# Second attention in 128x1024 pieces, and the layer norm of layer 1 without the reload of its last slab

## The diff under test

In the second attention, loads of G1 and X1 and stores of the output move 128x1024 elements instead of 128x512, in rings of four buffers; the load of piece w+2 stands ahead of the store of piece w. VectorE still works on 128x512 halves. The probability tiles P1 are a plain list of 16.
In the layer norm, the last 512 columns are not loaded from DRAM again: VectorE norms them from the io buffer that holds them, into xl, which is transposed and stored from there; io is free for its next load only after that. The fourth quarter's load, norm and store have 512 columns. The stores of XT1 move from the layer norm to the third slab of the W_base matmul.

```diff
--- before.py
+++ after.py
...
-NP1 = 24
+NO = 4 * NT
...
             m3 = Mem(nc, c3)
-            x1q = [m3.sb(f"x1q{i}", [128, 1024], F32) for i in range(4)]
+            x1q = [m3.sb(f"x1q{i}", [128, 1024 if i < 3 else 512], F32) for i in range(4)]
             xn1 = [m3.sb(f"xn1{i}", [128, 1024], BF16) for i in range(4)]
+            xl = [m3.sb(f"xl{i}", [128, 512], BF16) for i in range(2)]
             gwa = m3.sb("gwa", [128, NCH, 72], BF16)
             gl = m3.sb("gl", [128, 6, 32], F32)
             gs = m3.sb("gs", [128, 4, 4], F32)
             hm = [m3.sb(f"hm{i}", [128, 4, 8, 8], BF16) for i in range(2)]
-        g1 = [m.sb(f"g1{i}", [128, 512], F32) for i in range(4)]
-        xo = [m.sb(f"xo{i}", [128, 512], F32) for i in range(4)]
-        P1 = [m.sb(f"P1_{i}", [128, 512], BF16) for i in range(16, NP1)]
-        m.sb("pad1", [128, 4096], BF16)
-        P1 = [m.sb(f"P1_{i}", [128, 512], BF16) for i in range(16)] + P1
+        g1 = [m.sb(f"g1{i}", [128, 1024], F32) for i in range(4)]
+        xo = [m.sb(f"xo{i}", [128, 1024], F32) for i in range(4)]
+        P1 = [m.sb(f"P1_{i}", [128, 512], BF16) for i in range(NKT)]
         qp = [m.sb(f"qp{i}", [128, 8, 512], BF16) for i in range(2)]
         psU = [m.ps(f"psU{i}", [128, 512]) for i in range(4)]
         with contextlib.ExitStack() as c4:
...
-        def att_tile(n):
-
-            h, qb, j, dsl = n // 32, (n // 8) % NQB, (n % 8) // 2, n % 2
-            r, c = (4 * qb + j) * 128, h * 1024 + dsl * 512
-            return slice(r, r + 128), slice(c, c + 512)
+        def att_rows(w):
+
+            return slice((w % NT) * 128, (w % NT + 1) * 128), slice((w // NT) * 1024, (w // NT + 1) * 1024)
...
                 on.wait_ge(l_norm_v, 2 * (k // 4) + k % 4 + 1)
             else:
                 on.wait_ge(l_norm_s, 2 * (k // 4) + k % 4 - 1)
+            if k % 4 == 3:
+                on.wait_ge(l_last, k // 4 + 1)
...
                     tt, q = k // 4, k % 4
-                    for sl in (2 * q, 2 * q + 1):
+                    cols = 1024 if q < 3 else 512
+                    for sl in (2 * q, 2 * q + 1)[:cols // 512]:
                         d = sl * NT + tt
                         on.wait_ge(x1_out[d % 3], 16 * (d // 3 + 1))
                     if k >= 4:
                         norm_wait(on, k - 4)
-                    g.dma_start(out=x1q[q][:], in_=dram["X1"][tt * 128:(tt + 1) * 128, q * 1024:(q + 1) * 1024]
+                    g.dma_start(out=x1q[q][:, 0:cols],
+                                in_=dram["X1"][tt * 128:(tt + 1) * 128, q * 1024:q * 1024 + cols]
                                 ).then_inc(x1q_in[q], 16)
                 on.wait_ge(mm_done, NT * 16)
...
                         on.wait_ge(d_st, d - 2)
+                    if d - 3 >= 7 * NT:
+                        on.wait_ge(l_last, d - 3 - 7 * NT + 1)
                     s.dma_start(out=io[d % 3][:], in_=dram["G"][r, c]).then_inc(g_in[d % 3], 16)
                     on.wait_ge(d_add, d - 1)
                     s.dma_start(out=xio[d % 2][:], in_=dram["x0"][r, c]).then_inc(x_in[d % 2], 16)
                 def store_xn1(tt):
                     for q in range(4):
+                        cols = 1024 if q < 3 else 512
                         norm_wait(on, 4 * tt + q)
-                        s.dma_start(out=dram["XN1"][tt * 128:(tt + 1) * 128, q * 1024:(q + 1) * 1024],
-                                    in_=xn1[q][:]).then_inc(xn1_out[q], 16)
+                        s.dma_start(out=dram["XN1"][tt * 128:(tt + 1) * 128, q * 1024:q * 1024 + cols],
+                                    in_=xn1[q][:, 0:cols]).then_inc(xn1_out[q], 16)
+                    s.dma_start(out=dram["XN1"][tt * 128:(tt + 1) * 128, 7 * 512:8 * 512],
+                                in_=xl[tt % 2][:]).then_inc(xl_out[tt % 2], 16)
...
                 load_d(0)
                 load_d(1)
-                for d in range(NU + 3):
+                for d in range(NU + 2):
                     i = d - 7 * NT
...
                         r, c = tile(d)
                         on.wait_ge(d_add, d + 1)
                         s.dma_start(out=dram["X1"][r, c], in_=io[d % 3][:]).then_inc(x1_out[d % 3], 16)
-                    if 3 <= i < NT + 3:
-                        store_xt1(i - 3)
                 on.wait_ge(d_add, NU)
...
                         on.wait_ge(g_mul, d)
                         s.dma_start(out=vb[:], in_=dram["vscr"][:, :].rearrange("h d -> (h d)")[c]
                                     .partition_broadcast(128)).then_inc(vb_in, 16)
+                    if 2 * NT <= d < 3 * NT:
+                        store_xt1(d - 2 * NT)
                     on.wait_ge(g_mul, d + 1)
                     s.dma_start(out=dram["G1"][r, c], in_=io[d % 3][:]).then_inc(g1_out[d % 3], 16)
-                def load_o(n):
-                    r, c = att_tile(n)
-                    on.wait_ge(out_done[n % 4], 16 * (n // 4))
-                    s.dma_start(out=g1[n % 4][:], in_=dram["G1"][r, c]).then_inc(g1_in[n % 4], 16)
-                    on.wait_ge(o_add, n - 3)
-                    s.dma_start(out=xo[n % 4][:], in_=dram["X1"][r, c]).then_inc(xo_in[n % 4], 16)
+                def load_o(w):
+                    r, c = att_rows(w)
+                    on.wait_ge(out_done[w % 4], 16 * (w // 4))
+                    s.dma_start(out=g1[w % 4][:], in_=dram["G1"][r, c]).then_inc(g1_in[w % 4], 16)
+                    on.wait_ge(o_add, 2 * (w - 3))
+                    s.dma_start(out=xo[w % 4][:], in_=dram["X1"][r, c]).then_inc(xo_in[w % 4], 16)
                 on.wait_ge(mm_done, 3 * NU)
                 all_out(on, g1_out, NU)
-                for n in range(3):
-                    load_o(n)
-                for n in range(NU):
-                    if n + 3 < NU:
-                        load_o(n + 3)
-                    r, c = att_tile(n)
-                    on.wait_ge(o_add, n + 1)
-                    s.dma_start(out=dram["out"][r, c], in_=g1[n % 4][:]).then_inc(out_done[n % 4], 16)
-                all_out(on, out_done, NU)
+                for w in range(3):
+                    load_o(w)
+                for w in range(NO):
+                    if 1 <= w and w + 2 < NO:
+                        load_o(w + 2)
+                    r, c = att_rows(w)
+                    on.wait_ge(o_add, 2 * w + 2)
+                    s.dma_start(out=dram["out"][r, c], in_=g1[w % 4][:]).then_inc(out_done[w % 4], 16)
+                all_out(on, out_done, NO)
...
                         on.wait_ge(l_ev, k - 1)
                         for c in range(8):
-                            mm = t.transpose(psX[k % 2][:, c * 128:(c + 1) * 128],
-                                             xn1[q][:, c * 128:(c + 1) * 128], ident_b[:])
+                            src = (xn1[q][:, c * 128:(c + 1) * 128] if 8 * q + c < 28
+                                   else xl[tt % 2][:, (c - 4) * 128:(c - 3) * 128])
+                            mm = t.transpose(psX[k % 2][:, c * 128:(c + 1) * 128], src, ident_b[:])
                         mm.then_inc(l_tr, 1)
...
-                            sc.activation(xn1[q][:], x1q[q][:], AF.Identity, bias=lns[:, i - 1, 2:3],
-                                          scale=lns[:, i - 1, 1:2]).then_inc(l_norm_s, 1)
+                            cols = 1024 if q < 3 else 512
+                            sc.activation(xn1[q][:, 0:cols], x1q[q][:, 0:cols], AF.Identity,
+                                          bias=lns[:, i - 1, 2:3], scale=lns[:, i - 1, 1:2]).then_inc(l_norm_s, 1)
...
                             norm(tt - 1)
                         rstd(tt)
+                        on.wait_ge(l_stat, 3 * tt + 2)
+                        on.wait_ge(l_tr, 4 * (tt - 1))
+                        on.wait_ge(xl_out[tt % 2], 16 * (tt // 2))
+                        v.tensor_scalar(xl[tt % 2][:], io[d % 3][:], mv[:, tt, 0:1], lns[:, tt, 1:2],
+                                        OP.subtract, OP.mult).then_inc(l_last, 1)
                 norm(NT - 1)
...
                         on.wait_ge(av1_mm, n + 1)
-                        on.wait_ge(g1_in[n % 4], 16 * (n // 4 + 1))
-                        v.tensor_mul(g1[n % 4][:], psU[n % 4][:], g1[n % 4][:]).then_inc(o_mul, 1)
-                        on.wait_ge(xo_in[n % 4], 16 * (n // 4 + 1))
+                        w, cols = n // 2, slice(n % 2 * 512, n % 2 * 512 + 512)
+                        on.wait_ge(g1_in[w % 4], 16 * (w // 4 + 1))
+                        v.tensor_mul(g1[w % 4][:, cols], psU[n % 4][:], g1[w % 4][:, cols]).then_inc(o_mul, 1)
+                        on.wait_ge(xo_in[w % 4], 16 * (w // 4 + 1))
                         on.wait_ge(o_mul, n + 1)
-                        v.tensor_add(g1[n % 4][:], g1[n % 4][:], xo[n % 4][:]).then_inc(o_add, 1)
+                        v.tensor_add(g1[w % 4][:, cols], g1[w % 4][:, cols], xo[w % 4][:, cols]).then_inc(o_add, 1)
```

(10 more changed lines are left out.)

## The computation

```python
xn = layernorm(x)                                  # x: [2048, 4096] per core
Q, K, V = xn * q_bind, xn * k_bind, xn * v_bind    # 4 heads of 1024
attn = where(causal, sigmoid(4 * scale * Q @ K.T), 0)
s = attn @ V
g = silu(xn @ W_base.T + moe_lora(xn))
out = x + s * g
```

## The kernel as it stood

| what | value |
|---|---|
| time, median of 3 runs | 5457.61 us (5441.91 to 5494.35) |
| the profiled execution's own time | 5484.29 us |
| its span on the slowest core | 5482.6 us |
| TensorE matmul, busy | 4905.8 us (89%) |
| VectorE, busy | 1529.5 us (28%) |
| ScalarE, busy | 1381.6 us (25%) |
| GpSimd, busy | 141.1 us (3%) |
| moved by DMA | 666.11 MB, mean 121 GB/s |
| chain that ended last | PE 49%, DMA 13%, the sync engine's queue 2% |

### Profiler output for the unedited kernel

One profiled execution on the slowest core, in us unless ns is written; L12 is line 12 of the kernel. 1 busy time (PEld: TensorE's weight loads), 2 busy tenths in 40 slices (PEclk: granted clock), 3 DMA queues, 4 the chain that ended last, 5 costly groups with the idle time before them and its releaser, 6 DMA issues.

```text
span 5482.6 us, 75721 instructions; the slowest of 8 cores (5408.4 to 5482.6 us)
## 1 busy us (share of the span) xinstructions
PE 4905.8 (89%) x27348; PEld 2407.4 (44%) x27348; DVE 1529.5 (28%) x4049; ACT 1381.6 (25%) x2847; POOL 141.1 (3%) x151
## 2 busy tenths in 40 slices
PE   3688999999999599999999999976999999986687
PEld 2444555555555344444444444434444444332233
DVE  4434544555555200000022233332000000133233
ACT  3467655555555300000000000043000000010111
POOL 0000000000000000000000000011000000000000
PEclk8789999999999899999999999988999999997889
DMA  7454555555554432233576766699443333355655
GB/s 160 115 87 93 101 101 96 99 101 100 103 101 91 98 81 68 70 84 86 142 174 152 159 149 155 148 299 245 83 86 70 68 70 70 112 171 172 188 156 156
DMA packets 643515, 666.11 MB, mean 121 GB/s; under 512 B 373052, under 2 KB 443196, under 8 KB 641104
## 3 DMA queue, kind: packets, MB, share of 16 engines
q1 hardware_dynamic: 406352, 464.97, 30.7%
q0 software_dynamic: 218368, 162.74, 20.3%
q10 hardware_dynamic: 18432, 33.56, 1.7%
HBM read 521.76 MB, written 209.74 MB: 133 GB/s over the span
## 4 chain that ended last, share of the span: by engine, by line
PE 49%; DMA 13%; SPq 2%; issue 1%; DVE 0%; ACT 0%; another core or an unknown queue 0%; DVEq 0%; ACTq 0%; POOLq 0%
PE psU L895 47%; DMA out<-g 10%; DMA X<-io 1%; SPq L860 1%; DMA x1q<-X 1%; PE psU L900 1%; DMA XN<-xn 1%; SPq L823 1%; SPq L858 1%; PE psS L962 0%; DMA xo<-X 0%; PE psH L920 0%; PE psU L975 0%; PE psX L910 0%
## 5 line engine op out<-in xcount | busy, mean ns | idle before, releaser
L895 PE MATMUL psU<-wsl,BIG 128*128 128x512 bf16 x12288 | 2695.4, 381 | 59.1 <-DMA wsl<-WDQ 45.9
L895 PEld LDWEIGHTS psU<-wsl,BIG 128*128 128x128 bf16 x12288 | 1196.5, 98 | 1518.5 <-issue 112.7
L338 PE MATMUL psQ<-BIG,wq 128*128 128x512 bf16 x4096 | 1164.3, 384 | 0.0
L460 ACT ACTIVATE P<-psS,bias 128x128 bf16<-128x128 f32 (+3 forms) x1792 | 831.7, 561 | 462.0 <-PE psS L367 453.0
L338 PEld LDWEIGHTS psQ<-BIG,wq 128*128 128x128 bf16 x4096 | 385.2, 99 | 338.9 <-issue 33.2
L367 PE MATMUL psS<-QT,kT 128*128 128x512 bf16 (+3 forms) x1280 | 447.1, 350 | 77.0 <-ACT P L460 75.8
L1053 DVE TENSOR_TENSOR io<-psU,io 128x512 f32<-128x512 f32 x128 | 88.5, 692 | 1487.8 <-DMA io<-G 1127.1
L975 PE MATMUL psU<-BIG,P 128*128 128x512 bf16 x1088 | 284.9, 424 | 173.5 <-DVE g L1147 89.6
L378 PEld LDWEIGHTS psA<-V,P 128*128 128x128 bf16 x4352 | 291.9, 98 | 116.2 <-issue 5.9
L378 PE MATMUL psA<-V,P 128*128 128x129 bf16 x4352 | 335.4, 220 | 0.0
L1131 DVE TENSOR_TENSOR io<-io,vb 128x512 f32<-128x512 f32 x128 | 88.7, 693 | 841.4 <-ACT io L1018 793.8
(11 more groups left out here) (106 smaller groups left out, 2039.0 us busy)
## 6 DMA issues: line engine op xcount, KB each, us to landing
cvt<-wqq SPq DMA_DIRECT2D x128, 512.0 KB, 4.8
xq<-x SPq DMA_DIRECT2D x64, 512.0 KB, 8.5
wq<-wq POOLq DMA_DIRECT2D x32, 1024.0 KB, 15.9
WDQ<-wdq SPq DMA_DIRECT2D x128, 256.0 KB, 3.5
G<-io ACTq DMA_DIRECT2D x128, 256.0 KB, 2.3
wsl<-wo POOLq DMA_DIRECT2D x8, 4096.0 KB, 44.5
io<-G SPq DMA_DIRECT2D x128, 256.0 KB, 3.5
xio<-x SPq DMA_DIRECT2D x128, 256.0 KB, 3.9
```

The source lines that it names most:

```text
L338: mm = t.matmul(psQ[b % 2][:], wq[h % 2][:, c, :], BIG[:, 4 * qb:4 * qb + 4, c, :], start=(c == 0), stop=(c == NCH - 1))
L460: ex = sc.activation(P[g % NPB][:, a:b], psS[g % 3][:, a:b], AF.Exp, bias=bias[n % 4][:, col:col + 1])
L895: mm = t.matmul(psU[u % 4][:], BIG[:, tt, c, :], wsl[slot][:, c, :], start=(c == 0), stop=(c == NCH - 1 and stage < 2))
```

## A guess before measuring

The prediction took the second attention to be bound by the sync queue's store round trip and the layer norm by DMA. 5457.6 us less 145 and 40 gave about 5272 us, range 5210 to 5345.

## Timing with the edit

New time over old: 0.9675, so faster.

The changed kernel takes 0.9675 of the time of the kernel before, 95% interval 0.9592 to 0.9758; its undisturbed runs took 5281.32 and 5290.19 us, against a median of 5458.23 us before. In part of the executions of these kernels the cores of one die, sometimes of both, ran at a lower clock, and those cores and executions are left out of every comparison here.

What follows compares the result with a forecast made beforehand.

Steps and rivals of the forecast that it cites:

- The main cause: Second attention: the sync queue's store, issue, store chain, 4.24 us landing per store, about 663 of the stage's 713 us.
- half as many round trips: Second attention: 1024 columns leave 64 store round trips of the queue, where before there were 128 units.
- a longer distance between a store and the load that waits for it: Second attention: a load waits for a store a whole piece old, so the landing time leaves the chain.
- The attention that is left: Second attention after the change: estimated at 565 us, about 145 us less than before.
- TensorE's 540 us: Second attention: TensorE's own time that remains, the stage's 713 us less 173.5 us held ahead of the product with V.
- the clock: Second attention: TensorE's remaining 540 us shrink a little where the clock of 0.91 recovers; no separate size given.
- the first block of each head: Second attention: takes more time, having little matmul for as many bytes as other blocks; no separate size given.
- The layer norm's term: Layer norm: 4.2 MB reload dropped, 8.4 MB of XT1 moved; 12.6 MB at 265 to 325 GB/s, 40 us taken.
- Bound by DMA: Layer norm, 3552 to 3830 us: DMA sets the time, with shares 0.87, 0.99 and 1.02, moving 77 MB.
- The strongest way to the other side: Whole kernel: 512 KB transfers take twice as long, attention gains nothing, layer norm lengthens: 5490 us; no chance of its own.
- VectorE's new wait for the transposes: Layer norm, in the counter-case: waiting for the transposes of two tiles back lengthens it by 30 us.

## Afterwards

### Why the prediction was right in sum, and where its terms were off

The forecast was 5272 us, from 145 us less in the second attention and 40 us less in the layer norm. Measured were 0.9675 of 5458.23 us, about 5281 us. That the sum came so close is in part luck: on the slowest core the second attention gave 174 us, 29 more than forecast, and the layer norm gave 20, half of what was forecast, and the two errors nearly cancel.

**The main cause was named rightly: the landing of each store stood on the path of the second attention, and the change takes it off.** In the kernel before, the load of unit n+3 was queued ahead of the store of unit n and had to wait until the store of unit n-1 had landed, so the sync engine's queue waited 509.9 us of the 710 us of the attention for landings. In the changed kernel it waited 156.2 us for them. Over all eight cores the attention's median fell from 683 to 532 us, 151 us against the forecast of 145, which was reckoned from the slowest core's 713 us; from the slowest core before to the slowest core after it was 174 us. With this part of the change alone the attention took 534 us and the kernel 0.9705 of the time before.

**The forecast put the gain down to larger pieces; the order and the bytes in the rings are enough for it.** It named half as many round trips and a longer distance between a store and the load that waits for it, both by pieces of twice the size. With only the order changed (pieces of 128x512, the load of unit n+2 ahead of the store of unit n) the attention took 564 us. With only the size changed, in the old order, it took 569 to 577 us, and the queue still waited 453.8 us for landings: half as many round trips do not take the landing off the path. Either alone brings about three quarters of the gain. The rest is the reach of the rings: pieces of 128x512 in rings of eight (the load of unit n+5 ahead of the store of unit n), with transfers of 256 KB but as many bytes in the rings, took 529 us, no more than the changed kernel's 532. So transfers of 512 KB are not needed for the gain. Longer rings let a load wait for an older store and also let loads run further ahead, and no run tells these two apart.

The Trainium skill, page "DMA: Bandwidth & Descriptors", section "Measured (HBM→SBUF, 128 partitions, SWDGE, issued from GpSimd)", advises to batch transfers to 1 MiB or more for the sake of bandwidth. No run here moved 1 MiB at a time; below that, at equal bytes in the rings, transfers of 256 and of 512 KB gave 529 and 532 us, so the size did not decide this case.

**The attention that is left was set too long.** The forecast left 565 us, as TensorE's 540 us with little back from the clock and more for the first block of each head. It is 536 us on the slowest core. The clock was the term mis-sized: the mean granted clock of the stretch rose from 0.86 to 0.95, and the same matmuls took 486.8 us instead of 523.7. The first blocks do cost something, as forecast: of the changed kernel's 536 us on its slowest core TensorE idled 44.3 us ahead of the product with V, and the chain of waits has its stores of 15.02 and 16.98 us just where the second head begins and its rows of V and its share of XT1 are loaded.

**The layer norm's term was mis-sized: it priced the bytes at the rate of DMA and left out what the stage waits for once they are gone.** The forecast was 12.6 MB less at 265 to 325 GB/s, 40 us. The layer norm's stretch, counted to the end of the first W_base unit, lost 14 to 21 us (from the 281 to 288 us of kernels with the old layer norm to 267), and the first W_base matmul started 20 us earlier.

"Bound by DMA" was read from a DMA share of 0.99 and 1.02, and for the kernel before that was half the truth. From the start of the stretch to the issue of the W_base weights its share was 0.96 to 0.98 on all cores, and on five of the eight the chain of waits ran for more than half of that time through landings, as here on the slowest (X<-io is a store of X1, x1q<-X a load of X1 back, XN<-xn a store of normed rows):

```profile
3680.87 16.13 DMA X<-io
...
3697.59 9.20 DMA x1q<-X
...
3708.24 13.45 DMA XN<-xn
...
3725.05 14.69 DMA X<-io
```

On the other three cores it ran mostly through a loop over the engines. In the changed kernel the share is 0.89 to 0.90, and on all eight cores the chain runs mostly through this loop, tile after tile:

```profile
3610.03 7.56 PE psU L903 x32
...
3617.76 0.70 DVE io L1063
...
3618.56 0.70 DVE io L1066
...
3619.35 0.70 DVE l1st L1068
...
3620.15 0.38 DVE l1mv L1071
...
3620.73 1.01 ACT BIG L1009
...
3621.88 1.93 PE psX L920 x16
3623.80 7.51 PE psU L903 x32
```

This is a loop of 13.77 us (3610.03 to 3623.80) over three engines: a unit on TensorE, VectorE's multiply, add and statistics, then ScalarE, which takes the square root of the new tile before it copies the transposes of the tile two back, and then the transposes that waited for that copy. Before, the same loop took 13.8 to 15.0 us a tile where the slowest core's chain shows it (tiles at 3614.02, 3629.04, 3643.39, 3657.39 and 3671.22 us), so fewer bytes could gain only what the landings added to it. Two runs, one execution each, point the same way: with the copies put ahead of the square root the stretch fell by another 17 us to 250 with the bytes unchanged, the chain ran through landings again and the DMA share was 0.96 to 0.99; and with the 8.4 MB of XT1 put back the stretch rose by 11 us, where the rate of DMA would have charged 26 to 32 us. What ends the stretch in both kernels is the load of the first W_base weights: it was issued at 3781.2 us before and at 3767.8 us after, and landed in 50.4 and 43.8 us. Those 13.4 and 6.6 us are the 20 us. The load itself got shorter because the stores of XT1 are gone from beside it: with them put back it took 46.8 to 52.2 us on the eight cores, against 40.6 to 44.0 in the changed kernel and 43.6 to 55.8 in two kernels with the old layer norm.

**The strongest way to the other side** supposed that 512 KB take twice as long to land and that the attention then gains nothing. The first half held, 8.0 us after 4.1 us; the second did not follow, since the queue waited for landings only 156.2 us in all, after 509.9. VectorE's new wait for the transposes came to 15.1 us in nine waits on the slowest core, and the stretch became shorter all the same.

### What to carry to other kernels

In a queue that works in order, look at what a load waits for and what stands behind it: a load into a buffer whose store has just been issued makes every later store wait for that landing. Let the load trail by one more buffer, and give the rings enough bytes for the stretches with little compute; here the two together brought with 256 KB transfers what the changed kernel had with 512 KB. Where the DMA share is near 1, follow the chain of waits before pricing bytes by the rate: here the bytes of XT1 were worth little more than a third of that price, because a loop over the engines ran at nearly the same pace.

### What the runs showed of the hardware that was not expected

A store's landing time did not go by its own size alone. For 256 KB the median went from 4.1 us, at 169 GB/s in the kernel before, to 5.1 us with the order alone at 214 GB/s and to 6.8 us with rings of eight at 227 GB/s, while the attention became shorter each time. What sets it is open: stores of 512 KB took a median of 8.0 us in the changed kernel at 224 GB/s and of 9.4 us with the attention's part alone at 223, so the mean rate is not all of it. The shortest landing of a 256 KB store in the kernel before was 2.0 us. The Trainium skill, page "DMA: Bandwidth & Descriptors", section "Anatomy of one DMA — SWDGE (gpsimd) path", gives a fixed cost of about 2.0 us per transfer, mostly the receipt from the memory written to, with the bytes on top; by its fit 256 KB would take an estimated 2.6 us. It tells of transfers issued by GpSimd, and these are the sync engine's: the shortest one here lies below the fit and the median above it, and the measurement decides.

Most of the clock came back as the idle time went. The mean granted clock of the attention was 0.86 with 186 us of TensorE idle before, 0.93 with 74 us with the order alone, and 0.95 with 49 us in the changed kernel. On the slowest core 37 of the 174 us are matmuls that ran faster, not waits that went away: the 137 us of idle time taken out were worth about a quarter more than their own length.
